# Two mean sweeps over a sorted edge list: 128 runs of edges summed row by row, in place of a scan over turned tiles

**Trace summary.** How to read it: one execution, slowest core, us unless ns; L and a number is a source line. 1 busy time by engine, 2 the same in 40 slices (tenths; PEclk the granted TensorE clock), 3 DMA queues, 4 the chain that set the end, 5 groups by cost and what they waited for, 6 DMA issues and landing times. The chain is left out here.

```text
span 5695.5 us, 75749 instructions
## 1 busy us (share of the span) xinstructions
PE 3108.8 (55%) x16319; PEld 2310.3 (41%) x16319; DVE 2307.5 (41%) x4133; ACT 1224.8 (22%) x2253; POOL 3636.8 (64%) x3810
## 2 busy tenths in 40 slices
PE   1248888888578886355545442433333533333335
PEld 0235555555366664344444432333333323333333
DVE  3324444444467774355555563222222222222224
ACT  0012222222244442122222221111111211111111
POOL 2267777776701105777777765777777767777776
PEclk7579999999799997677777775555555655555557
DMA  9969999999289994343434333444444344444443
GB/s 234 301 200 299 300 304 301 298 299 295 81 279 322 326 318 113 86 111 104 112 103 113 102 107 111 127 134 128 136 127 136 112 126 134 128 134 129 134 135 95
DMA packets 701308, 1015.77 MB, mean 178 GB/s; under 512 B 151345, under 2 KB 403178, under 8 KB 691146
## 3 DMA queue, kind: packets, MB, share of 16 engines
q1 hardware_dynamic: 379672, 485.85, 26.0%
q0 software_dynamic: 134688, 301.60, 20.2%
q10 hardware_dynamic: 186780, 226.46, 11.7%
HBM read 580.89 MB, written 433.03 MB: 178 GB/s over the span
## 5 line engine op out<-in xcount | busy, mean ns | idle before, releaser
L1321 POOL DMA_INDIRECT gath<-sender_table,src_cols x1664 | 1569.9, 943 | 575.6 <-issue 505.3
L1404 DVE TENSOR_TENSOR_SCAN scan<-over_head,scan,bank 128x512 f32<-128x512 bf16 x416 | 532.4, 1280 | 1563.2 <-PE bank L1371 1534.5
L1361 PE MATMUL bank<-ident,gath 128*128 128x128 f32 x1664 | 464.2, 435 | 1276.8 <-DMA gath<-sender_table,src_cols 1276.8
L1594 POOL DMA_INDIRECT gath<-attention_table,src_cols x832 | 808.8, 972 | 262.9 <-issue 190.5
L1118 POOL DMA_INDIRECT gath<-joint_table,src_cols x832 | 788.9, 948 | 258.8 <-issue 189.8
L1361 PEld LDWEIGHTS bank<-ident,gath 128*128 128x128 f32 x1664 | 297.9, 217 | 1442.8 <-DMA gath<-sender_table,src_cols 1442.8
L1387 ACT ACTIVATE rows<-bank 128x512 f32<-128x512 f32 x416 | 248.4, 597 | 1850.8 <-PE bank L1371 1850.8
L746 POOL DMA_INDIRECT gath<-scan_rows,end_i x147 | 140.7, 957 | 570.1 <-ACTq L1521 526.2
L1371 PE MATMUL bank<-ident,scan 128*128 128x128 f32 x1664 | 440.8, 421 | 1.0 <-DVE scan L1404 1.0
L1293 DVE TENSOR_TENSOR_SCAN scan<-meta,scan,bank 128x512 f32<-128x512 bf16 x208 | 266.2, 1280 | 371.2 <-DVEq L1290 366.7
L1371 PEld LDWEIGHTS bank<-ident,scan 128*128 128x128 f32 x1664 | 361.6, 230 | 1.8 <-DVE scan L1404 1.8
(11 more groups left out here) (250 smaller groups left out, 4925.8 us busy)
## 6 DMA issues: line engine op xcount, KB each, us to landing
scan_rows<-rows SPq DMA_DIRECT2D x624, 256.0 KB
recv<-receiver_rows SPq DMA_DIRECT2D x416, 256.0 KB
attention_scan_rows<-rows ACTq DMA_DIRECT2D x208, 264.0 KB
receiver_rows<-gath ACTq DMA_DIRECT2D x26, 2048.0 KB, 12.1
factor_rows<-gath ACTq DMA_DIRECT2D x208, 256.0 KB
scan_rows<-rows ACTq DMA_DIRECT2D x208, 256.0 KB
gath<-factor_rows SPq DMA_DIRECT2D x208, 256.0 KB
over_head<-edge_meta SPq DMA_DIRECT2D x52, 1024.0 KB
```

What stands on the lines that cost most here:

```text
L1321: pool.indirect_dma_start(out=gath[s][:, c, 0:F], out_offset=None, in_=table[:, :], in_offset=bass.IndirectOffsetOnAxis(ap=src_cols[:, t:t ...
L1361: ins = pe.transpose(b[:, c * P:(c + 1) * P], gath[s][:, c, 0:F], ident[:, :])
L1404: v.tensor_tensor_scan(scan[i % 2][:, :], go_on, pre_ps[i % 2][:, :], scan[1 - i % 2][:, EB - 1:EB], ALU.mult, ALU.add).then_inc(e_scan, 1)
L1594: pool.indirect_dma_start(out=gath[s][:, c, :], out_offset=None, in_=att_d[:, :], in_offset=bass.IndirectOffsetOnAxis(ap=src_cols[:, t:t + ...
```

**Timings so far.**

- median of 3 runs: 5705.08 us (5684.68 to 5708.45)
- the profiled execution, its own time: 5697.5 us
- span of its trace: 5695.5 us
- VectorE busy (DVE): 2307.5 us
- GpSimd busy (POOL): 3636.8 us
- TensorE matmuls busy (PE): 3108.8 us

**Reference program.**

```python
def _mean_aggregate(h, src, dst, num_nodes):
    msgs = h[src]
    summed = jax.ops.segment_sum(msgs, dst, num_segments=num_nodes)
    deg = jax.ops.segment_sum(jnp.ones((src.shape[0],), h.dtype), dst, num_segments=num_nodes)
    deg = jnp.maximum(deg, 1.0)
    return summed / deg[:, None]
...
neigh = _mean_aggregate(x, src, dst, n)
h = x @ W_in[0] + neigh @ W_in[1]
h = jax.nn.relu(h)
neigh = _mean_aggregate(h, src, dst, n)
h = h @ W_out[0] + neigh @ W_out[1]
...
x = _layernorm(x + _L3_gnn_ref(x, ...), axis=-1)
```

**Change tried.** Edges are dealt out otherwise: partition p takes the 832 consecutive edges from 832p on, so tile t holds the t-th edge of each of 128 runs. A running sum of a run is then a step from tile to tile, `row(t) = row(t-1) * goes_on[t] + row(t)`, one VectorE instruction of 128x128 in place in the gathered rows, with no turning. Two buffers of 16 tiles take turns; each is stored to DRAM by one transfer of 8 KB per partition, 52 per sweep. A receiver whose edges cross from one run into the next is put right at the end of the sweep: the last rows of all runs are turned, carried over runs that belong whole to one receiver, turned back, and added to the row at the end of each run's leading segment, which is gathered from DRAM and scattered back. The node gathers wait for that. In the first mean sweep the runs of `src` and `dst` are loaded and the marks made.

```diff
+TR = 4 * CT
+HALVES = 2
+RUNS = T // TR
...
+                    chain(v.tensor_copy(end_row[:, :], end_f[:, :]))
...
-                    if g == 0 or g - 1 in checked:
+                    if k <= 3 and (g == 0 or g - 1 in checked):
...
             def gpsimd(pool):
-                for i in range(NB):
-                    s = i % RING
-                    if i >= RING:
-
-                        pool.wait_ge(e_pre, base + i - RING + 1)
-                    for c in range(CT):
-                        t = i * CT + c
-                        pool.indirect_dma_start(out=gath[s][:, c, 0:F], out_offset=None, in_=table[:, :],
-                                                in_offset=bass.IndirectOffsetOnAxis(ap=src_cols[:, t:t + 1], axis=0)).then_inc(gathered[s], 16)
+                if m == 0:
+                    pool.memset(src_run[:, :], 0).then_inc(run_filled, 1)
+                    pool.memset(dst_run[:, :], N).then_inc(run_filled, 1)
+                    pool.memset(before_run[:, :], -1).then_inc(run_filled, 1)
+                    pool.iota(run_start[:, :], pattern=[[0, 1]], base=0, channel_multiplier=T).then_inc(run_filled, 1)
+                    pool.wait_ge(run_loaded, 16 * 5)
+                for t in range(T):
+                    j = t // TR
+                    if t % TR == 0 and j >= HALVES:
+
+                        pool.wait_ge(e_scan, summed_before + (j - HALVES + 1) * TR)
+                        pool.wait_ge(stored[j % HALVES], stored_before + 16 * (j // HALVES))
+                    pool.indirect_dma_start(out=run_row(t), out_offset=None, in_=send_d[:, :],
+                                            in_offset=bass.IndirectOffsetOnAxis(ap=src_run[:, t:t + 1], axis=0)).then_inc(gathered[t // CT % RING], 16)
+                for s in range(HALVES):
+
+                    pool.wait_ge(stored[s], stored_before + 16 * (RUNS // HALVES))
+                pool.indirect_dma_start(out=lead_rows[:, :], out_offset=None, in_=scan_d[:, :],
+                                        in_offset=bass.IndirectOffsetOnAxis(ap=lead_end[:, :], axis=0)).then_inc(lead_in, 16)
+                pool.wait_ge(lead_summed, m + 1)
+                pool.indirect_dma_start(out=scan_d[:, :], out_offset=bass.IndirectOffsetOnAxis(ap=lead_end[:, :], axis=0),
+                                        in_=lead_rows[:, :], in_offset=None).then_inc(lead_out, 16)
+
+                pool.wait_ge(lead_out, 16 * (m + 1))
...
             def sync(sp):
...
+                if m == 0:
+                    sp.wait_ge(run_filled, 4)
+                    full = E // T
+                    for t, name in ((src_run, "src"), (dst_run, "dst")):
+                        sp.dma_start(t[0:full, :], a[name][0:full * T].rearrange("(p t) -> p t", t=T)).then_inc(run_loaded, 16)
+                        sp.dma_start(t[full:full + 1, 0:E - full * T], a[name][full * T:E].rearrange("(p t) -> p t", p=1)).then_inc(run_loaded, 16)
...
+                for j in range(RUNS):
+
+                    sp.wait_ge(e_scan, summed_before + (j + 1) * TR - 1)
+                    sp.dma_start(by_run[:, j * TR:(j + 1) * TR, :], run_rows[j % HALVES]).then_inc(stored[j % HALVES], 16)
 
             def tensor(pe):
...
+                pe.wait_ge(e_scan, summed_before + T - 1)
+                pe.transpose(bank[0][:, 0:P], run_row(T - 1), ident[:, :]).then_inc(last_turned, 1)
+
+                pe.wait_ge(carries_made, m + 1)
+                pe.transpose(bank[1][:, 0:P], carries[:, 0:P], ident[:, :]).then_inc(carries_turned, 1)
 
             def scalar(act):
...
-                    act.wait_ge(e_back, base + i + 1)
-                    act.activation(rows_flat[i % SLOTS][:, :, :], back_ps[i % 2][:, :].rearrange("p (c f) -> p c f", f=F), ACT.Copy).then_inc(e_rows, 1)
+                pass
 
             def vector(v):
...
-                    v.tensor_tensor_scan(scan[i % 2][:, :], go_on, pre_ps[i % 2][:, :], scan[1 - i % 2][:, EB - 1:EB], ALU.mult, ALU.add).then_inc(e_scan, 1)
...
+                for t in range(T):
+                    if t % CT == 0:
+
+                        v.wait_ge(gathered[t // CT % RING], gathered_before + 16 * CT * (t // (CT * RING) + 1))
+                    if t > 1:
+
+                        v.wait_ge(e_scan, summed_before + t - 1)
+                    if t > 0:
+                        v.scalar_tensor_tensor(run_row(t), run_row(t - 1), goes_on[:, t:t + 1], run_row(t), ALU.mult, ALU.add).then_inc(e_scan, 1)
+
+                v.wait_ge(e_scan, summed_before + T - 1)
+                v.wait_ge(last_turned, m + 1)
+                v.tensor_tensor_scan(carries[:, 1:P + 1], whole_row[:, :], bank[0][:, 0:P], 0.0, ALU.mult, ALU.add).then_inc(carries_made, 1)
+
+                v.wait_ge(lead_in, 16 * (m + 1))
+                v.wait_ge(carries_turned, m + 1)
+                v.scalar_tensor_tensor(lead_rows[:, :], bank[1][:, 0:P], goes_on[:, 0:1], lead_rows[:, :], ALU.mult, ALU.add).then_inc(lead_summed, 1)
```

**After the run.** The edit cost 1.2% of the run time.

The changed kernel takes 5763.33 us (median of 8 runs, 5754.06 to 5773.02) against 5693.49 us for the kernel before in the same series (8 runs, 5684.68 to 5708.45). The ratio is 1.012, 95% interval 1.0105 to 1.0134: about 70 us slower. The profiled execution took 5758.46 us, its trace spans 5756.7 us.

What follows compares the result with a forecast made beforehand. GpSimd's issue of 832 indirect gathers per sweep, one every 1.25 us, was taken as the bound. 5705 + 37 for the two seams + 7 for the edge-row loads = 5749 us; predicted 5748 us, range 5722 to 5785.

Steps and rivals of the forecast that it cites:

- That the removed work is worth nothing: In both sweeps: scans, transposes, row copies and half the store's hops already sit idle for the gathers; removing them gains nothing.
- That two buffers of 16 tiles do not stall the gathers: In the sweeps: filling one buffer takes 20 us; the other is free about 12 us after its last gather.
- The chain at the seam: Between a sweep's last gather and the first node gather: a serial chain adding 18 us per sweep, 37 for two.
- The landing of the last gather: First term at the seam: the last gather lands and is seen 4.5 us after its start.
- the last store of 1 MB: Term at the seam: half of a 2 MB store that takes 12.1 us, so 6 us.
- the gather of leading rows and the scatter: Terms at the seam: gather with landing 2.6 to 3.6 us; scatter back about 3.6 us.
- The load ahead of the first sweep: Before the first sweep's gathers: filling and loading the edge rows costs about 7 us by the same landing times.
- the starting value: Time of the whole kernel before the change, from which the forecast sum starts: 5705 us.
- The direction: Whole kernel: slower by over 0.5% at 0.79; within 0.5% at 0.17; faster by over 0.5% at 0.04.

**Why the time went where it did, and where the prediction held.**

**Main cause.** The change makes the kernel about 70 us slower, 1.2%, because what it removes was off the path, which is GpSimd's row of gathers, and what it adds ahead of these gathers and behind them is on it. It adds 37.4 us of filling and loading the edge rows ahead of the first sweep, 13.2 us of serial chain behind each of the two sweeps (the last sums and store, the leading rows gathered, corrected and scattered back), and 4.5 us within each: 37.4 + 26.3 + 8.9 = 72.6 by the traces. About 30 us of it hang on one number: two loads of 127 partitions each ran at a DMA share of 0.06, that of one engine of 16. With those loads alone cut into 112 and 15 rows the kernel took 5734.83 us in place of 5763.33, a ratio to before of 1.0066 in place of 1.012.

**That the removed work is worth nothing: right.** It was argued that GpSimd's issue, one gather every 1.25 us, sets the sweep, so that scans, transposes and copies are free. A sweep took 1037.3 us from first to last gather before, and 1037.2 us in a run of the new kernel with even its row sums left out. TensorE and ScalarE lost 818 and 248 us of busy time for no gain.

**That two buffers of 16 tiles do not stall the gathers: right.** It was argued that a buffer is stored and free well before it is filled again. No gap between two gathers of a sweep was longer than the usual 0.3 us.

**The chain at the seam: right in kind, somewhat large.** The node gathers were forecast to wait for a chain of landing, sums, store, gather, sum and scatter, 18 us more per sweep; 13.2 were measured. (The terms of that chain add up to 18.5 to 19.5 us, not quite the 20 it wrote, before the usual 1.25 us between two gathers is taken off.) The landing of the last gather was taken as 4.5 us and was 2.6. The 4.5 came from a single place at the end of a sweep of the kernel before; there the last block of tiles but one was seen 2.6 us after its last gather began. Why the very last took longer is open. Of the other terms, the last store of 1 MB was taken as half of a 2 MB one's 12.1 us, 6, and was 4.6; the gather of leading rows and the scatter were taken as up to 3.6 each, the 2.6 of a landing and the gather's own 0.94 on top, and were 2.6 and 2.5 in all, from the start to the next use. With the correction left out the seam shrank from 14.4 to 8.7 us, and with the row sums left out to 13.3 us, which shows that it is this chain.

**The load ahead of the first sweep: the step that failed.** The filling and loading of the edge rows was priced at 7 us by the landing times of small gathers, without asking how a transfer of 127 rows is spread. It took 37.4 us: the DMA share stood at 0.06 and the rate at 24 GB/s for 35 us. That the row count is the cause is shown by the split into 112 and 15 rows, same bytes and source, which starts the gathers 7.6 us after the first fill; with 120 and 7 rows it is 8.2 us. The 7 us would have been right for a load that spreads. The Trainium skill, DMA: Bandwidth & Descriptors, in its section Why a DMA increments its semaphore by 16 and not by 1, says that a transfer runs on the largest number of engines up to 16 that divides the outer dimension of both its sides, and names 127 partitions as a case of one engine. The traces agree with it for 127 (share 0.06), and 120 rows, which 16 does not divide, were fast too; on how many engines those ran was not read.

**A cost that was not foreseen: the gathers themselves.** Of the 1664 gathers 74 took about 1.05 us in place of 0.94 and one took 1.43, which makes nearly all of the 4.5 us per sweep. With the row sums left out the 74 vanish, so VectorE's sums stretch GpSimd's gathers. It is a matter of timing: each of the 74 met a sum that had begun 0.10 to 0.17 us before it, while some 750 gathers overlapped sums that, but for three, had begun at other moments, and were not stretched. The Trainium skill, SBUF — State Buffer, in its section Who interferes with whom, says that a VectorE instruction with two inputs in SBUF contends with a GpSimd instruction that reads SBUF. That fits: a sum reads two gathered rows from SBUF, and the gather of 1.43 us met a scan with both inputs in SBUF, whereas the scans of the kernel before took their rows from PSUM. Of its gathers, 255 began at least 0.10 us after such a scan did and at least 0.18 us before its end, and none of all 1664 took over 0.96 us. Which port or lock it is, no run here shows.

**The size.** The sum behind the forecast of 5748 us adds 44 us to the then known 5705. It was short by the 30 us of the loads and the 9 us of the stretched gathers, and long by 11 us at the seams; the increase measured was 70 us. Further runs of the kernel before moved its median from 5705 to 5693.5 us, so that the measured 5763 lies only 15 us above the forecast. That it lies so near owes something to luck: of the 39 us that were missed in the loads and gathers, the seams, priced 11 us too long, and the starting value, 12 us too high, make up 23. The direction was not luck: it followed from GpSimd's issue being the limit, which the runs bear out.

**What to carry to other kernels.**

When one engine's issue paces a stage, work taken off the other engines is worth nothing, and each wait added ahead of that engine's first instruction or behind its last one is paid in full. A running sum that starts many chains at once needs a repair at their edges, and that repair is serial: count its hops through DRAM at 2.5 to 4.6 us each. Before pricing a load by its bytes, look at how many partitions it has: here 127 in one transfer took 37.4 us to the first gather, and 112 and 15, or 120 and 7, about 8.

**What the runs showed of the hardware that was not expected.**

- Two loads of 412.8 KB over 127 partitions kept the DMA share at 0.06 and 24 GB/s for 35 us. As 112 + 15 rows the first gather could start 7.6 us after the first fill, as 120 + 7 rows after 8.2.
- While they ran, SyncE's queue was held for 6.63 and 15.65 us at the one-row transfers right behind them. In the kernel with 112 and 15 rows the same two transfers took 0.24 and 0.25 us to issue. What held the queue, no run shows.
- An indirect gather of GpSimd took up to 1.07 us in place of 0.94 when a VectorE sum of two SBUF rows had begun 0.10 to 0.17 us before it, and 1.43 us beside a scan of 1.96 us with both inputs in SBUF. With the sums left out the mean fell from 949 to 944 ns.
